# A vision tower on one core: no warming products between the projections, and the output weight's mean products moved behind the third norm

## The chip, the cores and the metric

The kernel runs on one core of one Trainium2 chip. The metric is device time in microseconds from one launch; lower is better.

## The reference, cut to what matters

Sixteen images of 36 tokens are embedded to 256 channels, pass a layer norm, a time mix block (RWKV: key, value and receptance projections, a decayed running softmax, an output projection), a channel mix block, another norm, and a quantised gated feed forward block. Around the change:

```python
def _L0_attn_ref(x, ...):
    h = layer_norm(x, ln1_w, ln1_b)
    ...
    k = xk @ Wk.T
    v = xv @ Wv.T
    sr = jax.nn.sigmoid(xr @ Wr.T)
    rwkv = sr * wkv(time_decay, time_first, k, v)
    x = x + rwkv @ Wo.T
    h = layer_norm(x, ln2_w, ln2_b)
    ...
    kk = jnp.square(jax.nn.relu(xk @ Wkey.T))
    kv = kk @ Wval.T
    x = x + jax.nn.sigmoid(xr @ Wrec.T) * kv
    return x
h = _L0_tok_ref(x, W, b)
h = h + _L0_attn_ref(_layernorm(h), ...)
h = h + _L0_ffn_ref(_layernorm(h), ...)
```

## The kernel before, in words

Channels lie on the partitions (two blocks of 128, `FB`), tokens on the free axis, in two halves of 8 images or 288 tokens (`CH`, index `c`). Everything is in float32 up to the feed forward block, whose products are in float16 with a high and a low part. Each engine has its own hand written list of steps, run strictly in that order; semaphores join the lists (`wait_ge`, `then_inc`). PSUM's eight banks are given out by hand (`TOKB`, `KB`, `OB`, `OMB` and so on).

TensorE's list around the change: `var1` finishes the first norm; `receptance_head(0, 0)` and `(0, 1)` project the first half of `xr`; `warm_heads` (L1158) issues `WARM1` = 12 warming products; `key_head(1)`, `receptance_head(1, ...)` and `value_head(1)` project the second half; `wkv_out(0)` (L1144) is the output projection of the first half; `out_means(0)` (L1194) and `half_var(1, 0)` (L1169) follow; `warm_mix` (L1161) waits for the values and issues `WARM2` = 18 warming products; then come `receptance(0)` and the channel mix (`keys`, `values`), with `wkv_out(1)`, `var2` and `out_means(1)` among them. A warming product (`warm`, L1154) multiplies the constant `mean_w` by itself, 128 columns, into a bank that nobody reads. The trace shows each float32 product as two records of a matmul.

The output weight is centred (`centre_out`, L385, `out_centre`, L788), so that the residual after `wkv_out` needs no subtraction of a mean for the second norm. The mean that was taken out is worked out apart: `out_means(c)` multiplies `wo_mean` by the result of `rwkv(c)`, ScalarE copies it from its bank to `lnr` (`out_mean`, L393), and VectorE adds it to `h` at the very end (`add_mean`, L794, after the feed forward block's last conversions). `rwkv(c)` (L765) writes its result into `xk`, which `mix(1, c, 1)` (L689) overwrites for the channel mix; that step therefore waits for `omean_done`, and `receptance(1)` and `values` wait for `omean_ready`.

VectorE's list around the change: `mix(0, 1, ...)`, `value_state(0)`, `logsig(0, 0)`, `numerator(0)`, `scaled(0)`, `rwkv(0)`, `maxima(1)`, `residual(0)`, `bonus_exponents(1)`, `exponents(1)`, `normalise(1, 0)`, `affine`, `shift`, `mix(1, 0, 0)`. ScalarE's: `quotient(0)`, `key_out(1)`, `soft_log(0, 0)`, `soft_abs(0, 1)`, `sigmoid_out(0, 0)`, then the squares and the root of the second norm.

Behind the third norm TensorE waits for it (L1349, L1350), issues 4 warming products, `spread_maxima(0)` (a transpose), `WARM4` = 8 warming products, and then `expand` (L1334), the gate projection, into banks `TILEB`.

Of the kernel before, what the change touches and what calls it, by code (L numbers as in the profile page):

```python
# [16 lines left out]
FB = D // P  # L17
# [2 lines left out]
PATCH = 3 * 16 * 16  # L20
PK = PATCH // P
WARM = 9
WARM1 = 12
WARM2 = 18
WARM3 = 3
WARM4, WARM5, WARM6 = 8, 12, 6
PIECES = 3
CH = 2
CI = IMGS // CH
# [25 lines left out]
def build(nc, patches_d, vecs_d, wtok_d, wk_d, wv_d, wr_d, wo_d, wrec_d, wkey_d, wval_d, wgate_d, wup_d,  # L55
# [3 lines left out]
    ALU = mybir.AluOpType  # L59
# [4 lines left out]
    with ctx:  # L64
# [13 lines left out]
        wk, wv, wr, wo, wrec = (sb(n, P, FB, D) for n in ("wk", "wv", "wr", "wo", "wrec"))  # L78
# [20 lines left out]
        wo_mean = sb("wo_mean", P, FB, P)  # L99
# [14 lines left out]
        dm, xk, xv, xr, tmp = (sb(n, P, CH, FB, CT) for n in ("dm", "xk", "xv", "xr", "tmp"))  # L114
# [19 lines left out]
        den = plain(10)  # L134
        ea = plain(11)
        num = plain(5)
# [14 lines left out]
        def rows(t):  # L151
# [29 lines left out]
        omean_done, omean_ready, h3_ready = sem("omean_done"), sem("omean_ready"), sem("h3_ready")  # L181
# [11 lines left out]
        h_ready, dev_ready, sq_ready, ln_ready, rstd_ready = (  # L193
            sem(n) for n in ("h_ready", "dev_ready", "sq_ready", "ln_ready", "rstd_ready"))
# [4 lines left out]
        kp_ready, v_ready, abs_ready, ea_ready, soft_ready, logsig_ready, sig_r_ready = (  # L199
            sem(n) for n in ("kp_ready", "v_ready", "abs_ready", "ea_ready", "soft_ready", "logsig_ready",  # L200
                             "sig_r_ready"))
# [5 lines left out]
        lnden_ready, quot_ready, scaled_ready, rw_ready = (  # L207
            sem(n) for n in ("lnden_ready", "quot_ready", "scaled_ready", "rw_ready"))
# [22 lines left out]
        def cols(t, c):  # L231
            return t[:, c, :, :]
# [15 lines left out]
        def bank(n, count=1):  # L248
            return ps[:, n, 0:CT] if count == 1 else ps[:, n:n + count, 0:CT]
# [7 lines left out]
        WTB = (0, 1, 4, 5, 0, 1, 0, 5, 4)  # L257
        OB, VAR2, RECB, KEYB, VALB = (4, 0), (7, 1), (4, 0), (2, 3), (6, 4)
        MEAN3, VAR3 = (6, 2), (7, 3)
        OMB = (6, 0)  # L260
        MEAN, VAR = (MEAN1, None, MEAN3), (VAR1, VAR2, VAR3)

        HALVED = ((0, 0), (1, 0), (2, 1))
# [76 lines left out]
        def _(act):  # L340
# [52 lines left out]
            def out_mean(c):  # L393
                act.wait_ge(omean_done, c + 1)
                act.activation(lnr[:, c, 1, :], bank(OMB[c]), ACT.Copy).then_inc(omean_ready, 1)

# [77 lines left out]
            gain_out(1)  # L474
            exps01(1)
            soft_log(0, 1)
            out_mean(0)
            sigmoid_out(0, 1)
            soft_abs(1, 0)
            relu(0, 0)  # L480
# [15 lines left out]
            square_hidden(0, 7)  # L496
            square(1, 1)
            rstd(1, 1)
            out_mean(1)
            soft_exp(1, 0)  # L500
            soft_log(1, 0)
            sigmoid_out(1, 0)
# [27 lines left out]
            def sigmoid_table():  # L530
                act.preload_act_table_set("sigmoid_and_others")

            sigmoid_table()

            def evacuate(dst, i, done, ready, m):
                for c in range(CH):
# [46 lines left out]
        def _(dve):  # L583
# [105 lines left out]
            def mix(n, c, j):  # L689
                dve.wait_ge(dm_ready, CH * n + c + 1)  # L690
                dst, m = (((xk, tmk), (xv, tmv), (xr, tmr)) if n == 0 else ((xr, ftmr), (xk, ftmk)))[j]
                if n == 1 and j == 1:
                    dve.wait_ge(omean_done, c + 1)
                for b in range(FB):
                    dve.scalar_tensor_tensor(imgs(dst, c, b), imgs(dm, c, b), m[:, b:b + 1],  # L695
                                             before(hn, c, b), ALU.mult, ALU.add).then_inc(mix_ready, 1)
# [68 lines left out]
            def rwkv(c):  # L765
                dve.wait_ge(quot_ready, c + 1)
                dve.wait_ge(scaled_ready, c + 1)
                dve.tensor_tensor(cols(xk, c), cols(num, c), cols(den, c), ALU.mult).then_inc(rw_ready, 1)

            def residual(c):  # L770
                dve.wait_ge(x0_ready, c + 1)
# [290 lines left out]
        def _(pe):  # L1062
            def product(dst, w, src, m, c, blocks):
                for k in range(blocks):
                    last = pe.matmul(dst, w[:, k, m * P:(m + 1) * P], src[:, c, k, :], start=(k == 0), stop=(k == blocks - 1))  # L1065
                return last
# [77 lines left out]
            def wkv_out(c):  # L1144
                if c == 0:
                    pe.wait_ge(wo_ready, FB)
                    pe.wait_ge(logsig_ready, 1)
                else:
                    pe.wait_ge(v_ready, CH)
                pe.wait_ge(rw_ready, c + 1)  # L1150
                for m in range(FB):
                    product(bank(OB[c] + m), wo, xk, m, c, FB).then_inc(o_done, 1)

            def warm(count, b):  # L1154
                for _ in range(count):
                    pe.matmul(ps[:, b, 0:P], mean_w[:, :], mean_w[:, :], start=True, stop=True)  # L1156

            def warm_heads():  # L1158
                warm(WARM1, 6)

            def warm_mix():  # L1161
                pe.wait_ge(v_ready, CH)
                warm(WARM2, 1)

            def half_mean(dst, src, c, b):
                return pe.matmul(dst, mean_w[:, :], src[:, c, b, :], start=(b == 0),  # L1166
# [27 lines left out]
            def out_means(c):  # L1194
                if c == 0:
                    pe.wait_ge(wo_mean_ready, FB)
                    pe.wait_ge(ln_ready, 2 * CH)
                    pe.wait_ge(kp_ready, CH)
                else:
                    pe.wait_ge(dev_ready, CH + 2)  # L1200
                for k in range(FB):
                    last = pe.matmul(bank(OMB[c]), wo_mean[:, k, :], xk[:, c, k, :],
                                     start=(k == 0), stop=(k == FB - 1))
                last.then_inc(omean_done, 1)

# [9 lines left out]
            def receptance(c):  # L1215
                if c == 0:
                    pe.wait_ge(dma["in_wrec"], 16)
                else:
                    pe.wait_ge(omean_ready, CH)
                    pe.wait_ge(ln_ready, 3 * CH)  # L1220
                pe.wait_ge(mix_ready, 3 * FB * CH + 2 * FB * c + FB)
                project(wrec, xr, RECB, rec_done, c)
# [12 lines left out]
            def values(c, m, k0=0, k1=HK):  # L1235
                if c == 0:
                    pe.wait_ge(dma["in_wval"], 16)
                    pe.wait_ge(omean_ready, 1)
                    pe.wait_ge(ln_ready, 2 * CH + 1)
                else:  # L1240
                    pe.wait_ge(logsig_ready, CH + 1)
                for k in range(k0, k1):
                    if m == 0 and k < ACT_SQ[c]:
                        pe.wait_ge(hid_ready, sum(ACT_SQ[:c]) + k + 1)
                    elif m == 0:
                        pe.wait_ge(hid_dve_ready, HK * c - sum(ACT_SQ[:c]) + k - ACT_SQ[c] + 1)
                    last = pe.matmul(bank(VALB[c] + m), wval[:, k, m * P:(m + 1) * P],  # L1247
                                     hidden[:, k, c * CT:(c + 1) * CT], start=(k == 0), stop=(k == HK - 1))
                if k1 == HK:
                    last.then_inc(val_done, 1)  # L1250
# [19 lines left out]
            var1()  # L1270
            receptance_head(0, 0)
            receptance_head(0, 1)
            warm_heads()
            key_head(1)
            receptance_head(1, 0)
            receptance_head(1, 1)
            value_head(1)
            wkv_out(0)
            out_means(0)
            half_var(1, 0)  # L1280
            warm_mix()
            receptance(0)
            keys(0, 0, 5)
            values(0, 0, 0, 4)
# [1 line left out]
            wkv_out(1)  # L1286
            values(0, 0, 4, 8)
            var2()
            out_means(1)
            values(0, 1, 0, 8)  # L1290
            receptance(1)
            keys(1, 0, 4)
# [12 lines left out]
            def spread_maxima(i):  # L1305
                pe.wait_ge(mx1_ready, i + 1)
                if i == 0:
                    pe.wait_ge(dev_ready, 3 * CH)
                    pe.wait_ge(ident_ready, 1)
                else:  # L1310
                    pe.wait_ge(top_ready, i)
                pe.transpose(ps[:, MXB, 0:P], mx1[:, i:i + 1].to_broadcast([P, P]), ident[:, :])\  # L1312
                    .then_inc(mxb_done, 1)
# [20 lines left out]
            def expand(w, done, ready, ns, before_ready=None):  # L1334
                for n in ns:
                    m, c = divmod(n, CH)
                    if 2 <= n < 6 and before_ready is None:
                        pe.wait_ge(wt_lo_ready, n + 1)
                    if n < 6 and before_ready is not None:
                        pe.wait_ge(before_ready, CH * FK - 6 + n + 1)  # L1340
                    if n >= 6:
                        pe.wait_ge(ready, n - 5)
                    lo_ready = xlo_ready if m == 0 and w is wgate else None
                    if lo_ready is not None:
                        pe.wait_ge(xhi_ready, c + 1)
                    split_product(bank(TILEB[n % 6]), w, tokens(x_hi), tokens(x_lo), range(FB), m, c, True, True, lo_ready, c + 1)\
                        .then_inc(done, 1)

            pe.wait_ge(dev_ready, 3 * CH)  # L1349
            pe.wait_ge(ln_ready, 4 * CH)  # L1350
            warm(4, 2)
            spread_maxima(0)
            warm(WARM4, 2)
            pe.wait_ge(wt_lo_ready, 3)
            expand(wgate, gate_done, gate_ready, range(CH * FK))
# [68 lines left out]
```

## Time and profile before

| | |
|---|---|
| median of 2 runs | 155.29 us (155.14 to 155.44) |
| the profiled execution | 155.46 us |
| its span, first to last instruction | 153.7 us |
| mean granted clock of TensorE | 0.956 of full |
| TensorE busy | 129.6 us (84%) |
| VectorE busy | 125.6 us (82%) |
| ScalarE busy | 80.8 us (53%) |
| GpSimd busy | 22.3 us (15%) |

All rows and windows count from the start of the span. Busy shares are means over stages with different limits. PE is TensorE's matmuls, DVE is VectorE, ACT is ScalarE; L12 is line 12 of the kernel.

### The profile page before, as it was taken

How to read it: one execution, taken by the hardware profiler on the slowest of the kernel's cores; microseconds unless marked ns; L12 is line 12 of the kernel's file. 1: busy time of each engine (PE TensorE's matmuls, PEld its weight loads, DVE VectorE, ACT ScalarE, POOL GpSimd, SP SyncE). 2: the span in 40 equal slices, each digit the busy share in tenths (PEclk: the TensorE clock that was granted, in tenths of full speed). 3: DMA queues.
4: the chain of work that ended last, by engine and by line, in shares of the span. 5: the costliest groups of instructions: out<-in, count | busy, mean ns of one | idle time of the engine just before them, and what ended most of it. 6: DMA issues, size and time to landing. Idle time of an engine off the chain costs nothing.

```text
span 153.7 us, 1990 instructions
## 1 busy us (share of the span) xinstructions
PE 129.6 (84%) x699; PEld 102.8 (67%) x699; DVE 125.6 (82%) x240; ACT 80.8 (53%) x154; POOL 22.3 (15%) x35
## 2 busy tenths in 40 slices
PE   7997999929699899999999998799999055638992
PEld 7864777926379677777777767668777035537771
DVE  0307999999799999589996989996679967999973
ACT  3012455926438367462688019736679597944400
POOL 3000000000000000000000000000049979750000
PEclk9999999999999999999999999999999855895999
DMA  5999990000000000000000000000000000000004
GB/s 156 366 415 411 423 397 7 0 0 0 2 0 0 4 2 0 0 0 0 0 0 4 0 0 0 0 0 6 0 0 0 0 0 4 0 0 0 0 0 154
DMA packets 3176, 9.03 MB, mean 59 GB/s; under 512 B 480, under 2 KB 992, under 8 KB 2912
## 3 DMA queue, kind: packets, MB, share of 16 engines
q1 hardware_dynamic: 3024, 8.91, 15.1%
q8 instruction: 5, 0.08, 0.2%
q10 hardware_dynamic: 144, 0.01, 0.1%
q14 instruction: 3, 0.02, 0.1%
HBM read 8.34 MB, written 0.59 MB: 58 GB/s over the span
## 4 chain that ended last, share of the span: by engine, by line
PE 61%; DVE 22%; POOL 7%; ACT 5%; issue 4%; DVEq 0%; POOLq 0%; ACTq 0%
PE ps L1065 21%; PE ps L1247 10%; PE ps L1156 4%; PE ps L1326 4%; PE ps L1331 4%; PE ps L1327 4%; PE ps L1083 4%; PE ps L1074 4%; POOL arena L312 3%; DVE mx L1007 3%; PE ps L1166 2%; POOL arena L320 2%; DVE arena L1011 2%; POOL arena L325 2%; DVE ffn_lo L633 2%
## 5 line engine op out<-in xcount | busy, mean ns | idle before, releaser
L1156 PE MATMUL ps<-mean_w 128*128 128x128 f32 x144 | 21.6, 314 | 3.7 <-POOL arena L336 1.4
L1156 PEld LDWEIGHTS ps<-mean_w 128*128 128x128 f32 x144 | 20.7, 227 | 4.6 <-POOL arena L336 1.8
L312 POOL TENSOR_SCALAR arena<-arena,fac 128x576 int16<-128x576 f32 x5 | 5.9, 1178 | 111.4 <-DVE fac L930 111.4
L1247 PE MATMUL ps<-front,wval 128*128 128x288 f32 x64 | 16.2, 406 | 0.0
L1065 PE MATMUL ps<-xk,wkey 128*128 128x288 f32 x64 | 16.0, 406 | 0.0
L538 ACT ACTIVATE arena<-ps,wrow 128x288 f32<-128x288 f32 x24 | 11.5, 498 | 7.1 <-PE ps L1331 7.1
L1065 PEld LDWEIGHTS ps<-xk,wkey 128*128 128x128 f32 x64 | 12.2, 190 | 3.4
L1247 PEld LDWEIGHTS ps<-front,wval 128*128 128x128 f32 x64 | 12.2, 190 | 3.4
L1326 PE MATMUL ps<-x_hi,ffn_hi 128*128 128x288 f16 x48 | 12.8, 286 | 0.3 <-DVE x_hi L948 0.3
L1327 PE MATMUL ps<-x_hi,ffn_lo 128*128 128x288 f16 x48 | 12.7, 286 | 0.0
L1312 PE MATMUL ps<-ident,mx 128*128 128x128 f32 x5 | 2.1, 414 | 10.4 <-DVE mx L911 10.3
L1331 PE MATMUL ps<-x_lo,ffn_hi 128*128 128x288 f16 x48 | 9.8, 286 | 0.0
L443 ACT ACTIVATE front<-ps 128x288 f32<-128x288 f32 x16 | 6.6, 410 | 4.3 <-PE ps L1065 4.3
L1312 PEld LDWEIGHTS ps<-ident,mx 128*128 128x128 f32 x5 | 0.8, 162 | 11.7 <-DVE mx L911 11.7
L436 ACT ACTIVATE ffn_hi<-ps 128x512 f16<-128x512 f32 x9 | 4.8, 587 | 6.1 <-PE ps L1140 6.1
L349 ACT ACTIVATE h<-ps,vecs 128x288 f32<-128x288 f32 x3 | 1.5, 500 | 10.7 <-PE ps L1074 6.9
L1326 PE MATMUL ps<-arena,ffn_hi 128*128 128x288 f16 x24 | 7.0, 291 | 0.0
L956 DVE TENSOR_REDUCE mx<-arena 128x1 f32<-128x576 f32 x6 | 4.5, 753 | 3.0 <-ACT arena L538 2.9
L1327 PE MATMUL ps<-arena,ffn_lo 128*128 128x288 f16 x24 | 6.9, 286 | 0.0
L1331 PE MATMUL ps<-arena,ffn_hi 128*128 128x288 f16 x24 | 6.9, 286 | 0.0
L1065 PE MATMUL ps<-xk,wk 128*128 128x288 f32 x16 | 4.4, 415 | 2.8 <-DVE xk L695 2.8
L1074 PE MATMUL ps<-front 128*128 128x288 f32 x24 | 6.2, 415 | 0.0
(163 smaller groups left out, 309.6 us busy)
## 6 DMA issues: line engine op xcount, KB each, us to landing
wkey<-wkey_dram SPq DMA_DIRECT2D x1, 1024.0 KB, 10.4
wval<-wval_dram SPq DMA_DIRECT2D x1, 1024.0 KB, 12.4
front<-patches_dram SPq DMA_DIRECT2D x3, 288.0 KB, 4.4
front<-patches_dram SPq DMA_DIRECT2D x1, 864.0 KB, 7.8
front<-wtok_dram SPq DMA_DIRECT2D x3, 256.0 KB, 3.9
ffn_raw<-wgate_dram SPq DMA_DIRECT2D x1, 768.0 KB, 6.2
ffn_raw<-wup_dram SPq DMA_DIRECT2D x1, 768.0 KB, 13.8
ffn_raw<-wdown_dram SPq DMA_DIRECT2D x1, 768.0 KB, 15.2
```

What stands on the lines that cost most here:

```text
L312: pool.tensor_scalar(dst[:, m, :], src[:, m, :], fac[:, i:i + 1], 0.0, ALU.mult, ALU.add)\
L436: act.activation(flat[:, g * 512:(g + 1) * 512], ps[:, WTB[g], :], ACT.Copy)\
L443: act.activation(hidden[:, m, c * CT:(c + 1) * CT], bank(KEYB[m % 2]), ACT.Relu)\
L538: act.activation(dst[:, m, c * CT:(c + 1) * CT], bank(TILEB[(CH * m + c) % 6]), ACT.Copy, scale=wrow[:, i, m:m + 1]).then_inc(ready, 1)
L1065: last = pe.matmul(dst, w[:, k, m * P:(m + 1) * P], src[:, c, k, :], start=(k == 0), stop=(k == blocks - 1))
L1074: last = pe.matmul(bank(TOKB[0] + m), wtok[:, k, m * P:(m + 1) * P], patches[:, 0, k, :], start=(k == 0), stop=(k == PK - 1))
L1083: last = pe.matmul(bank(TOKB[c] + m), wtok[:, k, m * P:(m + 1) * P], patches[:, c, k, :], start=(k == 0), stop=(k == PK - 1))
L1156: pe.matmul(ps[:, b, 0:P], mean_w[:, :], mean_w[:, :], start=True, stop=True)
L1247: last = pe.matmul(bank(VALB[c] + m), wval[:, k, m * P:(m + 1) * P], hidden[:, k, c * CT:(c + 1) * CT], start=(k == 0), stop=(k == HK - 1))
L1326: pe.matmul(dst, w[0][:, k, ws], hi(k, c), start=start and k == ks[0], stop=False)
L1327: pe.matmul(dst, w[1][:, k, ws], hi(k, c), start=False, stop=False)
L1331: last = pe.matmul(dst, w[0][:, k, ws], lo(k, c), start=False, stop=stop and k == ks[-1])
```

## The change

The two blocks of warming products and their functions go. `rwkv` writes into `tmp` rather than `xk`, and `wkv_out` and `out_means` read it there, so the waits that guarded `xk` go. `out_means(0)` and `out_means(1)` move behind the third norm, around `spread_maxima(0)`, into other banks (`OMB`); the first warming block there goes and `WARM4` falls from 8 to 3. ScalarE's two copies move behind the load of the sigmoid table, and `expand` waits for them before its second output tile.

```diff
--- before.py
+++ after.py
@@ -20,10 +20,8 @@
 PATCH = 3 * 16 * 16
 PK = PATCH // P
 WARM = 9
-WARM1 = 12
-WARM2 = 18
 WARM3 = 3
-WARM4, WARM5, WARM6 = 8, 12, 6
+WARM4, WARM5, WARM6 = 3, 12, 6
 PIECES = 3
 CH = 2
 CI = IMGS // CH
@@ -257,7 +255,7 @@
         WTB = (0, 1, 4, 5, 0, 1, 0, 5, 4)
         OB, VAR2, RECB, KEYB, VALB = (4, 0), (7, 1), (4, 0), (2, 3), (6, 4)
         MEAN3, VAR3 = (6, 2), (7, 3)
-        OMB = (6, 0)
+        OMB = (7, 3)
         MEAN, VAR = (MEAN1, None, MEAN3), (VAR1, VAR2, VAR3)
 
         HALVED = ((0, 0), (1, 0), (2, 1))
@@ -474,7 +472,6 @@
             gain_out(1)
             exps01(1)
             soft_log(0, 1)
-            out_mean(0)
             sigmoid_out(0, 1)
             soft_abs(1, 0)
             relu(0, 0)
@@ -496,7 +493,6 @@
             square_hidden(0, 7)
             square(1, 1)
             rstd(1, 1)
-            out_mean(1)
             soft_exp(1, 0)
             soft_log(1, 0)
             sigmoid_out(1, 0)
@@ -531,6 +527,8 @@
                 act.preload_act_table_set("sigmoid_and_others")
 
             sigmoid_table()
+            for c in range(CH):
+                out_mean(c)
 
             def evacuate(dst, i, done, ready, m):
                 for c in range(CH):
@@ -689,8 +687,6 @@
             def mix(n, c, j):
                 dve.wait_ge(dm_ready, CH * n + c + 1)
                 dst, m = (((xk, tmk), (xv, tmv), (xr, tmr)) if n == 0 else ((xr, ftmr), (xk, ftmk)))[j]
-                if n == 1 and j == 1:
-                    dve.wait_ge(omean_done, c + 1)
                 for b in range(FB):
                     dve.scalar_tensor_tensor(imgs(dst, c, b), imgs(dm, c, b), m[:, b:b + 1],
                                              before(hn, c, b), ALU.mult, ALU.add).then_inc(mix_ready, 1)
@@ -765,7 +761,7 @@
             def rwkv(c):
                 dve.wait_ge(quot_ready, c + 1)
                 dve.wait_ge(scaled_ready, c + 1)
-                dve.tensor_tensor(cols(xk, c), cols(num, c), cols(den, c), ALU.mult).then_inc(rw_ready, 1)
+                dve.tensor_tensor(cols(tmp, c), cols(num, c), cols(den, c), ALU.mult).then_inc(rw_ready, 1)
 
             def residual(c):
                 dve.wait_ge(x0_ready, c + 1)
@@ -1149,18 +1145,11 @@
                     pe.wait_ge(v_ready, CH)
                 pe.wait_ge(rw_ready, c + 1)
                 for m in range(FB):
-                    product(bank(OB[c] + m), wo, xk, m, c, FB).then_inc(o_done, 1)
+                    product(bank(OB[c] + m), wo, tmp, m, c, FB).then_inc(o_done, 1)
 
             def warm(count, b):
                 for _ in range(count):
                     pe.matmul(ps[:, b, 0:P], mean_w[:, :], mean_w[:, :], start=True, stop=True)
-
-            def warm_heads():
-                warm(WARM1, 6)
-
-            def warm_mix():
-                pe.wait_ge(v_ready, CH)
-                warm(WARM2, 1)
 
             def half_mean(dst, src, c, b):
                 return pe.matmul(dst, mean_w[:, :], src[:, c, b, :], start=(b == 0),
@@ -1194,12 +1183,8 @@
             def out_means(c):
                 if c == 0:
                     pe.wait_ge(wo_mean_ready, FB)
-                    pe.wait_ge(ln_ready, 2 * CH)
-                    pe.wait_ge(kp_ready, CH)
-                else:
-                    pe.wait_ge(dev_ready, CH + 2)
                 for k in range(FB):
-                    last = pe.matmul(bank(OMB[c]), wo_mean[:, k, :], xk[:, c, k, :],
+                    last = pe.matmul(bank(OMB[c]), wo_mean[:, k, :], tmp[:, c, k, :],
                                      start=(k == 0), stop=(k == FB - 1))
                 last.then_inc(omean_done, 1)
 
@@ -1216,7 +1201,6 @@
                 if c == 0:
                     pe.wait_ge(dma["in_wrec"], 16)
                 else:
-                    pe.wait_ge(omean_ready, CH)
                     pe.wait_ge(ln_ready, 3 * CH)
                 pe.wait_ge(mix_ready, 3 * FB * CH + 2 * FB * c + FB)
                 project(wrec, xr, RECB, rec_done, c)
@@ -1235,7 +1219,6 @@
             def values(c, m, k0=0, k1=HK):
                 if c == 0:
                     pe.wait_ge(dma["in_wval"], 16)
-                    pe.wait_ge(omean_ready, 1)
                     pe.wait_ge(ln_ready, 2 * CH + 1)
                 else:
                     pe.wait_ge(logsig_ready, CH + 1)
@@ -1270,15 +1253,12 @@
             var1()
             receptance_head(0, 0)
             receptance_head(0, 1)
-            warm_heads()
             key_head(1)
             receptance_head(1, 0)
             receptance_head(1, 1)
             value_head(1)
             wkv_out(0)
-            out_means(0)
             half_var(1, 0)
-            warm_mix()
             receptance(0)
             keys(0, 0, 5)
             values(0, 0, 0, 4)
@@ -1286,7 +1266,6 @@
             wkv_out(1)
             values(0, 0, 4, 8)
             var2()
-            out_means(1)
             values(0, 1, 0, 8)
             receptance(1)
             keys(1, 0, 4)
@@ -1334,6 +1313,8 @@
             def expand(w, done, ready, ns, before_ready=None):
                 for n in ns:
                     m, c = divmod(n, CH)
+                    if n == 1 and before_ready is None:
+                        pe.wait_ge(omean_ready, CH)
                     if 2 <= n < 6 and before_ready is None:
                         pe.wait_ge(wt_lo_ready, n + 1)
                     if n < 6 and before_ready is not None:
@@ -1348,8 +1329,9 @@
 
             pe.wait_ge(dev_ready, 3 * CH)
             pe.wait_ge(ln_ready, 4 * CH)
-            warm(4, 2)
+            out_means(0)
             spread_maxima(0)
+            out_means(1)
             warm(WARM4, 2)
             pe.wait_ge(wt_lo_ready, 3)
             expand(wgate, gate_done, gate_ready, range(CH * FK))
```

## Rows read from the trace of the kernel before

**Rows 1.** The page: shares of the chain by engine, and the granted clock in 40 slices
```profile
PEclk9999999999999999999999999999999855895999
...
PE 61%; DVE 22%; POOL 7%; ACT 5%; issue 4%; DVEq 0%; POOLq 0%; ACTq 0%
```

**Rows 2.** The chain in order of time, from 36 to 82 us: start us, us, what
```profile
36.63 2.19 PE ps L1065 x8
...
44.52 0.97 PE ps L1202 x4
...
50.86 0.14 issue
51.00 7.03 PE ps L1065 x28
...
67.32 0.97 PE ps L1202 x4
...
72.17 9.70 PE ps L1065 x40
```

**Rows 3.** TensorE's timeline, 26 to 47 us: start us, us, instruction
```profile
26.65 2.10 PE L1065 MATMUL ps<-xr,wr 128*128 128x288 f32 x8
28.59 2.84 PE L1156 MATMUL ps<-mean_w 128*128 128x128 f32 x24
34.24 2.18 PE L1065 MATMUL ps<-xk,wk 128*128 128x288 f32 x8 [2.81 <-DVE xk L695]
...
46.30 4.18 PE L1156 MATMUL ps<-mean_w 128*128 128x128 f32 x36
```

**Rows 4.** Four windows: stretch, us, busy by engine, then granted clock, DMA share, GB/s
```profile
121.00:122.00 1.00, 0.00 (x0) 0.00 (x0) 1.00 (x3) 0.33 (x1) 1.00 (x2) 0.80 0.00 0
131.00:132.00 1.00, 0.45 (x3) 0.05 (x1) 0.93 (x4) 1.00 (x3) 0.60 (x1) 0.58 0.00 0
138.00:139.00 1.00, 0.00 (x0) 0.00 (x0) 0.96 (x4) 0.00 (x0) 0.00 (x0) 0.84 0.00 0
142.00:143.00 1.00, 1.00 (x10) 0.75 (x8) 1.00 (x3) 1.00 (x3) 0.00 (x0) 0.96 0.00 0
```

**Rows 5.** TensorE's timeline, 122 to 142 us, pause before in brackets
```profile
122.89 0.47 PE L1312 MATMUL ps<-ident,mx 128*128 128x128 f32 x1 [3.68 <-DVE mx L911]
124.50 1.62 PE L1156 MATMUL ps<-mean_w 128*128 128x128 f32 x6 [1.14 <-DVE mx L990]
128.42 0.47 PE L1312 MATMUL ps<-ident,mx 128*128 128x128 f32 x1 [2.30 <-DVE mx L911]
...
139.01 0.47 PE L1312 MATMUL ps<-ident,mx 128*128 128x128 f32 x1 [3.19 <-DVE mx L911]
139.27 2.77 PE L1156 MATMUL ps<-mean_w 128*128 128x128 f32 x12
```

**Rows 6.** VectorE's timeline, 40 to 72 us
```profile
40.17 0.76 DVE L763 TENSOR_TENSOR arena<-arena 128x576 f32<-128x576 f32 x1 [0.24 <-ACT arena L415]
...
46.65 0.75 DVE L716 TENSOR_TENSOR arena<-arena 128x576 f32<-128x576 f32 x1
47.51 0.76 DVE L670 TENSOR_TENSOR xv<-dev,lnr 128x576 f32<-128x576 f32 x1
...
70.76 0.95 DVE L695 SCALAR_TENSOR_TENSOR xr<-dm,vecs,hn 128x288 f32<-128x288 f32 x2
```

**Rows 7.** ScalarE's timeline, 45 to 102 us
```profile
45.05 0.44 ACT L357 ACTIVATE sq<-dev 128x288 f32<-128x288 f32 x1 [0.32 <-DVE dev L774]
...
97.52 1.28 ACT L531 ACT_TABLE_LOAD   x1
101.52 0.50 ACT L538 ACTIVATE arena<-ps,wrow 128x288 f32<-128x288 f32 x1 [2.71 <-PE ps L1331]
```

**Rows 8.** TensorE's timeline, 98 to 101 us
```profile
98.52 1.95 PE L1156 MATMUL ps<-mean_w 128*128 128x128 f32 x16
100.53 0.28 PE L1326 MATMUL ps<-x_hi,ffn_hi 128*128 128x288 f16 x1
```

## The prediction, made before the change was run

> **What bounds the kernel now.** I read the chain that ended last first. Its shares [rows 1] put 61% of the span on TensorE and 22% on VectorE, but over the whole kernel they say little, because the change touches two stages with different limits. In order of time the same chain [rows 2] separates them. Up to 51 us it goes from engine to engine: TensorE's receptance products (36.63, 2.19 us), two steps of ScalarE, VectorE's `scaled` and `rwkv`, then `wkv_out(0)` and the mean product `out_means(0)` (44.52, 0.97 us). From 51.00 on TensorE itself is the chain: 28 products in 7.03 us with no pause, and so on to 90 us, `out_means(1)` among them (67.32, 0.97 us).
>
> The second view is TensorE's own instructions around the two places of the change [rows 3]. The 12 warming products (24 records, 2.84 us) fill time in which nothing else can be issued: the key projection of the second half starts at 34.24 after 2.81 us of waiting for VectorE. The 18 of `warm_mix` (36 records from 46.30, 4.18 us) end at 50.48, and the next projection starts at 51.00, when VectorE delivers its input. So neither block delays anything; as work they are free to remove. What they do is keep TensorE from standing idle, so the third view is the granted clock. It is full in every slice but some of the last ones [rows 1], and there the one-microsecond rows date the steps [rows 4]: a mean of 0.80 in 121 to 122 is a fall to half at 121.60, 0.58 in 131 to 132 a return at 131.84, 0.84 a fall at 138.68, 0.96 a return at 142.08. (At half, the clock is 1.2 GHz; at full, 2.4.) Beside them stand TensorE's pauses [rows 5]: 3.68 us before 122.89, with the fall 2.39 us into it; 3.19 us before 139.01, with the fall 2.86 us into it. The pause of 2.81 us [rows 3] brought no fall. The returns came 3.42 us after work restarted at 128.42 and 3.07 us after the restart at 139.01; work at 124.50, followed by another pause, had brought none.
>
> **First pause, behind `warm_heads`.** Without the 12 products TensorE's last work ends at 26.65 + 2.10 = 28.75 and the key projection starts at 34.24 [rows 3]: 5.49 us idle, where 3.19 were enough for a fall. I take it that the clock is at half when the projection starts. Price of half: 24 records of a warming product took 2.84 us at full clock, 118 ns each [rows 3]; 12 took 2.77 us at half, 231 ns each [rows 5]. In a stretch of t us at half, t x (1 - 118/231) = 0.49 t is lost. The restart is dense, like the one at 139.01, so I take its 3.07 us: 1.5 us lost (1.7 with 3.42). All of it falls inside the key projection, whose 2.18 us become more than 3.4. The receptance products behind it start at 36.63, while the key products ended at 34.24 + 2.18 = 36.42, so 0.21 us is absorbed and 1.3 us remains. It is passed on: `scaled(0)` at 40.17 waited 0.24 us for the ScalarE step that follows those products [rows 6], and everything on VectorE is queued behind it. The term is **+1.3 us**. Ends: -0 if the clock holds; 7.3 us at half (124.50 to 131.84, the longest time from a restart to a return) would lose 3.6 us less the slack, 3.4.
>
> **`out_means(0)` off the chain.** It stood between `wkv_out(0)` and the two variance products, 0.97 us [rows 2]. The second variance product needs ScalarE's square, done at 45.05 + 0.44 = 45.49 [rows 7], and `out_means(0)` ended at 44.52 + 0.97 = 45.49; so without it only the first variance product, 0.49 us, leaves the path. VectorE cannot use all of that: `normalise(1, 0)` ran at 47.51, and the instruction ahead of it in the queue takes until 46.65 + 0.75 = 47.40 [rows 6]. The wait for the square root is replaced by VectorE's own queue. I take **-0.15 us**, with ends 0 and -0.49.
>
> **Second pause, behind `warm_mix`.** The last variance product now ends at about 46.0 (plus the shift) and `receptance(0)` starts at about 50.85: 4.85 us idle, again more than both pauses with a fall. The same dense restart follows, and this time nothing absorbs it, since from 51.00 TensorE is the chain [rows 2]: 0.49 x 3.07 = **+1.5 us**. Ends: 0, and 0.49 x 7.3 = 3.6.
>
> **`out_means(1)` off the chain.** Its 0.97 us would let `values(0, 1)` end at 72.17 - 0.97 = 71.20 rather than 72.17 [rows 2]. But `receptance(1)` then waits for VectorE's `xr`, ready at 70.76 + 0.95 = 71.71 [rows 6], and starts at 71.85, with the 0.14 us of issue that stood between VectorE and TensorE at 50.86 [rows 2]. A start after a pause is dearer: 28 products took 7.03 us, 251 ns each, against 40 in 9.70, 242 ns each [rows 2], about 0.24 us of filling. 71.85 + 0.24 is 0.08 us before 72.17: **-0.1 us**, ends 0 and -0.97.
>
> **The moved products and the rest.** Behind the third norm two mean products (0.97 us each) take the place of the 4 + 8 warming products (the 8 are 16 records from 98.52 to 100.47 [rows 8]); with the three warming products left, 0.97 + 0.71 = 1.68 us stands behind the transpose, less than the 1.95 us before. The first scaled product is set by VectorE at 100.53, so nothing is late. Two ScalarE copies are queued behind the load of the sigmoid table (97.52 to 98.80), and ScalarE then had nothing to do until 101.52 [rows 7]; the second copy ends near 100.2, ahead of the second output tile, which now waits for it. Cost 0; if the cover failed, one copy late, about 0.4 us. The copies, the waits on `omean_done` and `omean_ready` and the write into `tmp` instead of `xk` in the middle of the kernel are off the path (0 either way, at most 0.4 us). No DMA moves and no queue of SyncE or GpSimd is passed.
>
> **Sum**, against the profiled execution of 155.46 us (span 153.7 and 1.8 around it; the median of the runs is 155.29): 155.46 + 1.3 - 0.15 + 1.5 - 0.1 = 158.0 us, slower by 1.7%.
>
> One rule changes this sum little. The Trainium skill, "TensorE: Matmul & The Clock Gate", section "What's actually happening", says the penalty of a ramp of the clock is under 1% of a typical kernel's span. By that, two ramps would cost under 3.1 us together and the time would stay under 158.3; the rows give 2.8 for the two.
>
> **Rivals.**
> *The clock holds in both pauses.* Then both blocks were idle filling, only the two small gains remain, and the time is 155.46 - 0.25 = 155.2, no slower. For it: 2.81 us idle brought no fall. Against: 3.19 and 3.68 did, and these pauses are longer. It is decided by the granted clock at the restart near 34 us. 7%.
> *Only the first pause lets the clock fall.* The second is shorter by 0.6 us and moves with the first delay. 155.46 + 1.3 - 0.25 = 156.5. The rows, with falls 2.4 and 2.9 us into a pause, speak against it. 9%.
> The Trainium skill, same page, section "Seeing it yourself", shows a run in which the clock fell 5.2 us after the last product; by that the first pause would just have a fall and the second none. The traces here do not agree, with 2.39 and 2.86 us.
> *A late fall goes away.* With later work on another beat the fall at 138.68 may not come. Its 12 warming records took 2.77 us at half [rows 5] and would take 12 x 0.118 = 1.4 at full; of the 1.35 I count 1.0, as VectorE's input is not far ahead: 157.0. For it: the fall came only 0.3 us before the pause ended. Against: the pause itself is not changed. 14%.
> *The half clock lasts longer.* Work at 124.50 did not bring the clock back, and each restart here has a short pause soon behind it. With 5.5 us at half in each, 2.7 - 0.2 and 2.7 us are lost: 155.46 + 5.2 - 0.25 = 160.4. 16%.
>
> **How the numbers follow.** My forecast, both falls with a return after 3.1 to 3.4 us, has 52%; its own range is 157.3 to 158.7. The remaining 2% is for what I do not see. A measurement of this kernel can tell about 2%, that is 3.1 us, from no change: 158.4 divides "same" from "slower". A third of the forecast's 52% lies above it (0.17), with nearly all of the longer half clock (0.15): slower 0.32. The rest of the forecast, the late fall, the single fall and most of the held clock are the same: 0.65. Faster by 2% (152.2) has no mechanism here: 0.03. The range from 155.8 to 160.2 leaves out the held clock and the worst of the long half clock.
>
> **What would show it.** Right: granted clock 0.50 in 34 to 37 us, the key projection near 3.7 us instead of 2.18, `scaled(0)` near 41.5; again 0.50 for about 3 us from 52, after which full; `receptance(1)` starting after a short wait for VectorE; the first scaled product still set by VectorE. Wrong: a clock of 1.00 throughout 28 to 56 us (the held clock), one fall alone, or half clock beyond 4 us after a restart.

## The result, and the profile after

The changed kernel takes 160.23 us (median of 11 runs, 159.40 to 161.65) against 155.70 us for the kernel before (10 runs): a ratio of 1.0298, 95% interval 1.0257 to 1.0338. Ratios here and below leave out executions that ran disturbed, so they are not always the quotient of the medians. The forecast was 158.0 with a range from 155.8 to 160.2, so the direction and the place were right, the size was not. The profiled execution of the changed kernel took 160.45 us, with a span of 158.7.

The first view of it is the page: TensorE's busy tenths and the granted clock in 40 slices (the clock answers to [rows 1]).

```profile
PE   7996999419954399999899998879999344656993
...
PEclk9999999985899569999999999999999955795999
```

The clock now has two valleys in the first half, where it was full in every slice before. The windows of one microsecond date their edges; the columns are those of [rows 4], the granted clock stands third from the right.

```profile
34.00:35.00 1.00, 0.06 (x1) 0.09 (x1) 1.00 (x3) 0.00 (x0) 0.00 (x0) 0.63 0.00 0
41.00:42.00 1.00, 1.00 (x6) 0.79 (x5) 0.96 (x3) 0.00 (x0) 0.00 (x0) 0.96 0.00 0
51.00:52.00 1.00, 0.00 (x0) 0.00 (x0) 0.96 (x3) 1.00 (x2) 0.00 (x0) 0.66 0.00 0
58.00:59.00 1.00, 1.00 (x5) 0.75 (x4) 0.96 (x2) 0.65 (x1) 0.00 (x0) 0.92 0.00 0
```

Read as in the prediction, a fall at 34.26, a return at 41.08, a fall at 51.32, a return at 58.16. TensorE's timeline shows what it did meanwhile (start us, us, instruction, pause before in brackets; the projections answer to [rows 3]):

```profile
27.35 2.10 PE L1061 MATMUL ps<-xr,wr 128*128 128x288 f32 x8
34.94 4.18 PE L1061 MATMUL ps<-xk,wk 128*128 128x288 f32 x8 [5.49 <-DVE xk L691]
38.91 3.19 PE L1061 MATMUL ps<-xr,wr 128*128 128x288 f32 x8
41.94 2.10 PE L1061 MATMUL ps<-xv,wv 128*128 128x288 f32 x8
...
54.12 4.17 PE L1061 MATMUL ps<-xr,wrec 128*128 128x288 f32 x8 [4.53 <-DVE xr L691]
```

The pause behind the first receptance products is the 5.49 us that was worked out, and the key projection runs wholly at half clock, 4.18 us instead of 2.18. But half clock does not end inside it: the receptance products behind it still need 3.19 us. From the restart at 34.94 to the return at 41.08 it is 6.14 us, twice what the prediction took; behind the second pause 54.12 to 58.16, 4.04 us.

The chain that ended last carries these through (start us, us, what; it answers to [rows 2]):

```profile
34.94 7.17 PE ps L1061 x16
...
43.46 0.77 DVE arena L759
...
54.12 9.02 PE ps L1061 x28
...
76.97 9.94 PE ps L1061 x40
86.91 0.48 PE ps L1181 x2
...
103.18 0.15 DVE mx L907
...
155.96 0.52 DVE x L1053
```

Two rows of the chain of the kernel before, behind those of [rows 2]:

```profile
98.14 0.16 DVE mx L911
...
150.98 0.52 DVE x L1057
```

Line by line against the chain of before: `scaled(0)` at 43.46 stood at 40.17, 3.29 us later, of which 0.70 was there before the pause, in the embedding (see the last section), so the first pause costs **2.59**. `receptance(0)` at 54.12 stood at 51.00, 3.12 later: **-0.17** for `out_means(0)`. Its 28 products take 9.02 us instead of 7.03: **+1.99**. From there the lag is 5.12 us, and at 86.91, where the 40 products ended at 81.87 before, 5.04: **-0.08** for `out_means(1)`. The step to the first transpose's maximum, 103.18 against 98.14, is 5.04 later too; the last instruction, 155.96 against 150.98, is 4.98 later, and the spans differ by 5.0. So 0.70 + 2.59 - 0.17 + 1.99 - 0.08 = 5.03, the whole difference between the two executions, 4.99; without the 0.70, which belongs to the execution, 4.33, near the 4.5 us between the medians.

### The profile page after: what moved, and what is told of

The parts are those of the page before. It is cut to its first block, busy times and chain, and to the rows that moved or that the text cites. A ratio compares the mean times of both kernels' runs of the same rounds, so it can differ in the third digit from the quotient of the medians.

```text
span 158.7 us, 1830 instructions
## 1 busy us (share of the span) xinstructions
PE 127.0 (80%) x621; PEld 97.2 (61%) x621; DVE 125.6 (79%) x240; ACT 81.0 (51%) x154; POOL 22.4 (14%) x35
## 4 chain that ended last, share of the span: by engine, by line
PE 60%; DVE 23%; POOL 7%; ACT 5%; issue 4%; DVEq 0%; POOLq 0%; ACTq 0%
PE ps L1061 25%; PE ps L1230 7%; PE ps L1152 4%; PE ps L1305 4%; PE ps L1070 4%; PE ps L1310 4%; PE ps L1306 4%; PE ps L1079 4%; POOL arena L310 3%; DVE mx L1003 3%; POOL arena L318 2%; PE ps L1155 2%; DVE arena L1007 2%; POOL arena L323 2%; DVE ffn_lo L631 2%
## 5 line engine op out<-in xcount | busy, mean ns | idle before, releaser
L1152 PE MATMUL ps<-mean_w 128*128 128x128 f32 x66 | 12.3, 360 | 3.7 <-POOL arena L334 1.4
L1152 PEld LDWEIGHTS ps<-mean_w 128*128 128x128 f32 x66 | 11.6, 268 | 4.5 <-POOL arena L334 1.8
L1061 PE MATMUL ps<-xk,wk 128*128 128x288 f32 x16 | 6.4, 560 | 5.5 <-DVE xk L691 5.5
L1061 PE MATMUL ps<-xr,wrec 128*128 128x288 f32 x16 | 6.3, 559 | 5.2 <-DVE xr L691 5.2
L1061 PEld LDWEIGHTS ps<-xk,wk 128*128 128x128 f32 x16 | 4.0, 260 | 7.4 <-issue 6.2
L1061 PEld LDWEIGHTS ps<-xr,wrec 128*128 128x128 f32 x16 | 4.0, 260 | 7.2 <-issue 6.0
L1070 PE MATMUL ps<-front 128*128 128x288 f32 x24 | 6.9, 449 | 0.0
```

What stands on the lines that cost most here:

```text
L1070: last = pe.matmul(bank(TOKB[0] + m), wtok[:, k, m * P:(m + 1) * P], patches[:, 0, k, :], start=(k == 0), stop=(k == PK - 1))
```

## The experiments

Each label is one kernel; a ratio is to the kernel before, on the same chip (its medians there are 155.78 to 155.92 us). "Clock theory" in the expectations is the account above: the loss is the half clock behind the two pauses. What a pause costs in a trace is reckoned as there: for the first, how late `scaled(0)` is less how late the key projection starts, and for the second, the time of the 28 products less 7.03 us.

**e1_heads_back.** The first block back in the changed kernel:

```diff
             receptance_head(0, 1)
+            warm_heads()
             key_head(1)
```

> The changed kernel with the 12 products of warm_heads back. Clock theory: the first pause is filled, no fall before the key projection, and the 2.6 us go that scaled(0) came late in the trace after; the second pause keeps its 2.0: about 157.6 us. Rival (the loss comes from the moved mean products or from tmp in place of xk): no more than 0.3 us less than the changed kernel, about 160. Two views of the half clock behind the second pause: if its length depends on the instant at which work restarts, it differs from the 4.04 us of the trace after (anything from 3 to 7); if on the kind of work behind the restart, it is 4.0 again.

Measured: 158.04 us (4 runs), 1.0174 (1.0112 to 1.0237). The first pause brought no fall. So the clock theory's 157.6 is met within 0.5 us and the rival is out. TensorE's timeline and the windows of e1_heads_back:

```profile
50.46 4.18 PE L1063 MATMUL ps<-xr,wrec 128*128 128x288 f32 x8 [4.53 <-DVE xr L693]
```

```profile
49.00:50.00 1.00, 0.00 (x0) 0.00 (x0) 0.96 (x3) 0.14 (x1) 0.00 (x0) 0.58 0.00 0
55.00:56.00 1.00, 1.00 (x4) 0.71 (x3) 1.00 (x2) 0.32 (x1) 0.00 (x0) 0.50 0.00 0
```

Behind the second pause the clock fell at 49.16 and returned at 56.00 (the next window shows 1.00); work had restarted at 50.46, so 5.54 us at half clock, not 4.04, in front of the same products.

**e2_mix_back.** The other block instead:

```diff
             half_var(1, 0)
+            warm_mix()
             receptance(0)
```

> The changed kernel with the 18 products of warm_mix back. Clock theory: the second pause is filled, its 2.0 us go: about 158.2 us, the first fall stays. Rival (move or tmp): about 160. Half clock behind the first pause: by the instant, different from 6.14 us; by the kind of work, 6.1 again.

Measured: 157.34 us (4 runs), 1.0094 (1.0069 to 1.0119), 0.9 below the expected 158.2. TensorE's timeline and the windows of e2_mix_back:

```profile
34.56 4.18 PE L1063 MATMUL ps<-xk,wk 128*128 128x288 f32 x8 [5.49 <-DVE xk L693]
```

```profile
33.00:34.00 1.00, 0.00 (x0) 0.00 (x0) 1.00 (x3) 0.00 (x0) 0.00 (x0) 0.75 0.00 0
40.00:41.00 1.00, 1.00 (x5) 0.81 (x4) 0.97 (x2) 0.00 (x0) 0.00 (x0) 0.84 0.00 0
```

No fall in the second pause; in the first one at 33.50, a return at 40.32, and work from 34.56: 5.76 us at half clock. The 0.9 us are found in the trace, of an execution of 157.50 us: against the trace after, the embedding is 0.38 us shorter, the first pause costs 2.40 instead of 2.59, and the end of the kernel is 0.38 shorter, because its late half clock did not come (see e5). The two blocks give back 160.23 - 158.04 = 2.2 and 160.23 - 157.34 = 2.9 us, 5.1 together, and both at once (the next run) 4.9: the terms add up, though their split is not that of the one trace after.

**e3_move_only.** Both blocks back, so that the mean products' move stands alone.

> The changed kernel with both warming blocks back: the move of the mean products alone. Clock theory with the prediction's two small terms: 0.25 us under the kernel before, about 155.4 against 155.7, same within noise. Rival (the move costs): 2 to 4 us slower than before.

Measured: 155.36 us (10 runs), 0.9982 (0.9948 to 1.0017). The move costs nothing. Its gain of 0.25 us is smaller than the interval, but the traces show it: relative to the chain before, the lag changes by about -0.17 and -0.08 us at the same two places in e1, e3 and e6, and by less than 0.02 in e4, which leaves the mean products where they were. The profiled execution, of 157.29 us, held something else. TensorE's timeline and the windows of e3_move_only:

```profile
29.44 2.84 PE L1154 MATMUL ps<-mean_w 128*128 128x128 f32 x24
35.09 3.61 PE L1063 MATMUL ps<-xk,wk 128*128 128x288 f32 x8 [2.81 <-DVE xk L693]
```

```profile
34.00:35.00 1.00, 0.00 (x0) 0.00 (x0) 1.00 (x4) 0.00 (x0) 0.00 (x0) 0.78 0.00 0
```

Here the clock fell, at 34.56, in the very pause of 2.81 us that [rows 3] show without a fall, and the key projection took 3.61 us; at `scaled(0)`, which ran at 42.24, that is 42.24 - 40.17 - (35.09 - 34.24) = 1.22 us. So 12 products do not guard that pause in every execution.

**e4_no_warm_only.** The kernel before without the two blocks, the mean products in their old places.

```diff
-            warm_heads()
             key_head(1)
...
-            warm_mix()
             receptance(0)
```

> The kernel before without the two warming blocks, the mean products where they were. Clock theory: both falls, as in the changed kernel, and the move's 0.25 us missing: about 160.4. Here the second pause is shorter by about 0.5 us (4.4), so that its fall is less sure: down to 158.4 in an execution without it. Rival (the move costs): about 155.7, as before.

Measured: 160.55 us (4 runs, 157.87 to 161.37), 1.0198 (1.0110 to 1.0287). The blocks alone make the loss, though the four runs are spread widely and the interval is wide. TensorE's timeline and the windows of e4_no_warm_only (an execution of 161.37 us):

```profile
53.69 3.87 PE L1065 MATMUL ps<-xr,wrec 128*128 128x288 f32 x8 [4.53 <-DVE xr L695]
```

```profile
53.00:54.00 1.00, 0.31 (x1) 0.30 (x2) 1.00 (x3) 0.00 (x0) 0.00 (x0) 0.97 0.00 0
57.00:58.00 1.00, 1.00 (x5) 0.77 (x4) 0.96 (x3) 0.41 (x1) 0.00 (x0) 0.82 0.00 0
```

The second pause is 4.53 us, not 4.4, and here its fall comes at 53.94, 0.25 us behind the restart, with a return at 57.36. The two pauses cost 2.39 and 1.69 us, 4.1 together; 1.5 us more than before stand at the end of the kernel (see e5).

**e5_same_again.** The changed kernel, not edited, for a second trace.

> The changed kernel, unchanged, profiled once more. If the length of the half clock depends on the instant at which work restarts, the lengths behind the two pauses differ from 6.14 and 4.04 us of the first execution, anywhere from about 3 to 7, and the time differs by half of the difference. If they are set by the work, both come out the same within 0.2 us.

Measured: 160.62 us. TensorE's timeline and the windows of e5_same_again:

```profile
34.14 4.18 PE L1061 MATMUL ps<-xk,wk 128*128 128x288 f32 x8 [5.49 <-DVE xk L691]
38.11 2.79 PE L1061 MATMUL ps<-xr,wr 128*128 128x288 f32 x8
...
52.92 3.97 PE L1061 MATMUL ps<-xr,wrec 128*128 128x288 f32 x8 [4.53 <-DVE xr L691]
```

```profile
32.00:33.00 1.00, 0.00 (x0) 0.00 (x0) 1.00 (x1) 0.00 (x0) 0.00 (x0) 0.83 0.00 0
39.00:40.00 1.00, 1.00 (x4) 0.72 (x3) 0.39 (x1) 0.58 (x2) 0.00 (x0) 0.76 0.00 0
49.00:50.00 1.00, 0.00 (x0) 0.00 (x0) 1.00 (x2) 1.00 (x3) 0.00 (x0) 0.86 0.00 0
56.00:57.00 1.00, 1.00 (x5) 0.75 (x4) 0.97 (x3) 0.07 (x1) 0.00 (x0) 0.72 0.00 0
```

A fall at 32.66, a return at 39.48, a fall at 49.72, a return at 56.56: 5.34 us at half clock behind the first restart and 3.64 behind the second, where the first trace had 6.14 and 4.04. The pauses, 5.49 and 4.53, are the same to the hundredth. Same instructions, same pauses, other lengths: what is left of the half clock at a restart depends on the instant at which the fall came, 1.48 and 3.20 us ahead of the restart here, 0.68 and 2.80 in the first trace. In all four, fall to return is 6.82 to 6.84 us.

Half of the difference would be 0.6 us less time, but the execution took 160.62 us, 0.17 more than the first. The end of the 40 products did come 1.40 us earlier, 0.80 of it in the embedding and 0.6 by the shorter half clock. The end of the kernel took it back. From the chain and the windows of e5_same_again:

```profile
75.57 9.94 PE ps L1061 x40
...
156.13 0.52 DVE x L1053
```

```profile
141.00:142.00 1.00, 0.00 (x0) 0.00 (x0) 1.00 (x3) 0.00 (x0) 0.00 (x0) 0.94 0.00 0
148.00:149.00 1.00, 1.00 (x7) 0.68 (x6) 1.00 (x3) 0.00 (x0) 0.00 (x0) 0.65 0.00 0
```

From the end of the 40 products to the last instruction it is 156.13 - 85.51 = 70.62 us here, 155.96 - 86.91 = 69.05 in the first trace and 150.98 - 81.87 = 69.11 in the kernel before. The late half clock around the last transpose makes the difference: it lasted from 141.88 to 148.70 here, and from 143.48 to 146.90 there. In e4, e6 and e8, whose edits leave the end of the kernel alone, it also lasted 6.8 us, and the stretch took 70.57 to 70.63; in e1 and e3 it lasted 3.4 us, and the stretch took 69.40 and 69.11; in e2 it did not come, and the stretch took 68.67. So one execution can differ from another by 2 us in a place that no edit touched, and a time, of one execution or of four, has to be read together with a trace.

**e8_half_dose.** Half of each block in the changed kernel:

```diff
-WARM1 = 12
-WARM2 = 18
+WARM1 = 6
+WARM2 = 9
```

> The changed kernel with half of each warming block back, 6 and 9 products: pauses of about 4.1 and 2.4 us instead of 5.5 and 4.5. If any pause above 3.2 us brings the fall and shorter ones seldom do: the first term stays (2.6), the second goes mostly: about 158.0. If the cost goes with the length of the pause: half of the 4.6 us, about 157.8 with both falls seen in the trace, each restart shorter at half clock. The granted clock at the two restarts tells them apart.

Measured: 159.98 us (4 runs), 1.0270 (1.0236 to 1.0305). Neither view is met: by the medians, half the products bring back almost nothing of the 4.5 us. TensorE's timeline and the windows of e8_half_dose:

```profile
28.50 1.50 PE L1154 MATMUL ps<-mean_w 128*128 128x128 f32 x12
34.15 4.18 PE L1063 MATMUL ps<-xk,wk 128*128 128x288 f32 x8 [4.15 <-DVE xk L693]
...
52.76 3.87 PE L1063 MATMUL ps<-xr,wrec 128*128 128x288 f32 x8 [2.48 <-DVE xr L693]
```

```profile
32.00:33.00 1.00, 0.00 (x0) 0.00 (x0) 1.00 (x1) 0.00 (x0) 0.00 (x0) 0.66 0.00 0
39.00:40.00 1.00, 1.00 (x5) 0.76 (x4) 0.38 (x1) 0.59 (x2) 0.00 (x0) 0.93 0.00 0
52.00:53.00 1.00, 0.24 (x1) 0.27 (x2) 1.00 (x3) 0.00 (x0) 0.00 (x0) 0.90 0.00 0
56.00:57.00 1.00, 1.00 (x5) 0.70 (x5) 0.96 (x3) 0.33 (x1) 0.00 (x0) 0.89 0.00 0
```

The first pause, 4.15 us, still has its fall, at 32.32, with 4.99 us at half clock behind the restart. The second, only 2.48 us, has one as well: at 52.80, just after the restart, with a return at 56.22. In this trace, of an execution of 160.32 us, the pauses cost 2.02 and 1.69 us, 3.7 together against 4.6 in the first trace of the changed kernel and 4.0 in e5; 1.5 us of its time are the longer late half clock. The cost does not go with the length of the pause: 2.48 us cost 1.69 where 4.53 cost 1.99 and 1.79. Once the fall comes, the price is whatever is left of the half clock.

**e6_heads_22.** The move alone with the first pause filled to its end:

```diff
-WARM1 = 12
+WARM1 = 22
```

> The move alone, with 22 warming products in the first pause instead of 12, which end about 0.4 us ahead of the key projection. In the trace of the move alone the clock fell in the 2.81 us left by 12 products, and the key projection ran at half for 2.9 us. If such falls come in some executions of the kernel before too, this one is never above it: about 155.0 us against 155.7, its slow executions (157 and more) gone. If 12 products are enough: 155.4, no difference from the move alone.

Measured: 155.38 us (12 runs, 154.76 to 156.68), 0.9989 (0.9958 to 1.0020). The ratio cannot be told from 1, so the expected gain of 0.7 us is not shown. The highest run is 156.68; among the 23 runs of the kernel before beside it the highest is 158.28, and five lie above 157.9. That fits occasional falls in the 2.81 us pause, and the mean granted clock of those five, 0.934 or 0.935, is below that of the other 18 (0.943 to 0.956). But such a fall cost 1.2 us in e3, and the five lie 2.2 to 2.5 above the median; the longer late half clock, 1.5 us, would make up the rest. No execution of that kernel above 157 us was traced, so this stays argued.

**e7_tail_filled, e9_tail_short, e10_tail_even.** On top of e6, the pauses of the feed forward block are filled. e9 leaves `WARM3` at 3; e10 sets it to 9 and puts four more products behind the third transpose.

```diff
-WARM3 = 3
-WARM4, WARM5, WARM6 = 3, 12, 6
+WARM3 = 12
+WARM4, WARM5, WARM6 = 3, 22, 6
...
+            warm(13, 7)
             spread_maxima(2)
...
             weights(6, 9)
+            warm(8, 7)
             pe.wait_ge(prod_pool_ready, 1)
```

> The kernel of the run before with the pauses of the feed forward block filled too: 13 warming products ahead of the third transpose, 12 for 3 behind its successor, 8 behind the last transposed weights, 22 for 12 ahead of the last transpose. Clock theory: no fall from 119 us on, the last transpose and the 6 products behind it run at full clock, and the first down product starts with VectorE's first converted tile, 1.0 us sooner; the transposes give 0.3 more: about 153.8 us. If the fills themselves get in the way (the last transpose queued behind 22 products): 155 or above.

> The kernel with the filled tail, but 3 warming products again instead of 12 ahead of the fourth transpose, where in that trace 12 of them at half clock took 4.54 us on the chain and made the transpose 0.6 us late. If that was the price: about 154.6 us. If the shorter block lets the clock fall again in the next pause and the end is slow: 155.3 or more.

> The filled tail with 4 more warming products behind the third transpose (none of them waits) and 9 instead of 12 behind the wait that follows. If the two gaps of 0.78 and 1.28 us there brought the fall at 125.22: no fall any more, the 9 at full clock take 2.1 us and are out of the way: about 154.3 us. If the fall comes all the same, 9 at half take 4.2 us and the transpose is 0.2 us late: about 155.0.

Measured: e7 155.20 us (12 runs), 0.9959 (0.9935 to 0.9983); e9 154.78 us (7 runs), 0.9929 (0.9904 to 0.9955); e10 154.98 us (12 runs), 0.9962 (0.9941 to 0.9983). e7 falls short of 153.8. Its timeline of TensorE shows why:

```profile
122.84 0.32 PE L1302 MATMUL ps<-ident,mx 128*128 128x128 f32 x1 [0.78 <-DVE mx L909]
124.44 4.54 PE L1154 MATMUL ps<-mean_w 128*128 128x128 f32 x24 [1.28 <-DVE mx L988]
128.82 0.27 PE L1302 MATMUL ps<-ident,mx 128*128 128x128 f32 x1
```

The clock fell at 125.22, 0.78 us after the 12 products had begun, and they kept the transpose behind them waiting: 128.82 - 122.84 = 5.98 us after the transpose before it, 5.53 in the kernel before [rows 5]. Filling costs time when it stands ahead of chain work at half clock. With the two remedies, e9 meets its 154.6 within 0.2: its trace has a fall at 125.12 as well, but the clock returns at 131.94 and is full at the last transpose. In e10's trace the granted clock does not fall, but its median is 0.7 above the 154.3 that was expected. The end of e10's timeline:

```profile
138.71 0.32 PE L1302 MATMUL ps<-ident,mx 128*128 128x128 f32 x1 [0.96 <-DVE mx L909]
138.87 1.50 PE L1154 MATMUL ps<-mean_w 128*128 128x128 f32 x12
140.85 0.30 PE L1316 MATMUL ps<-arena,ffn_hi 128*128 128x288 f16 x1 [0.48 <-DVE arena L1038]
```

From the last transpose to the first down product it is 2.14 us, against 3.03 before (139.01 to 142.04), and the product now waits for VectorE. Only half of these 0.9 us reaches the end: from the end of the 40 products to the last instruction it is 68.65 us, against 69.11 before and 68.67 in e2; the third down product starts at 141.35, 0.5 us behind the first, when VectorE's next step is done. All three versions lie below the kernel before, by 0.4 to 0.7% with intervals that leave out 1; e9 has the lowest median, 3.4% below the changed kernel (154.78 / 160.23). Between e9 and e10 the runs do not decide.

## Why the prediction was wrong, point by point

*What bounds the two stages.* Right: the lag of each pause came through whole, on the first by way of the receptance products and `scaled(0)`, on the second on TensorE itself.

*Both pauses bring a fall.* Right, with pauses of 5.49 and 4.53 us; forecast were 5.49 and 4.85. (The first variance product does not follow at once: TensorE waits 0.27 us for ScalarE's square ahead of it, so the pause begins 0.3 us later than reckoned.) The rival in which the clock holds, and the one with a fall in the first pause alone, are out in both traces. By the Trainium skill's example, "TensorE: Matmul & The Clock Gate", section "Seeing it yourself", a fall 5.2 us after the last product, the second pause would have kept its clock; here the fall came 1.73 and 1.33 us after the last product (the pauses began at 54.12 - 4.53 = 49.59 and 52.92 - 4.53 = 48.39, the falls came at 51.32 and 49.72).

*The length of half clock behind a restart.* This is the step that failed: "The restart is dense, like the one at 139.01, so I take its 3.07 us". The term was mis-sized: 6.14 and 5.34 us behind the first pause, 4.04 and 3.64 behind the second, with 5.54, 5.76 and 4.99 in e1, e2 and e8. At 0.49 of those times, the first term is 0.49 x 6.14 = 3.0 and measured 2.59 behind the slack (forecast 1.3), the second 2.0 and measured 1.99 (forecast 1.5). The price of half clock was right, and the prediction's own sign of being wrong, half clock beyond 4 us behind a restart, is there.

The time to the return was counted from the restart; in the traces it goes with the fall. Behind restarts with dense work, fall to return was 6.82 to 6.84 us where the fall came 0.68 to 3.20 us ahead of the restart, and 3.40 to 3.42 where it came close to it (0.33 ahead in [rows 4], 0.53 ahead in e3, 0.04 behind in e8, 0.25 behind in e4). The 3.07 us were taken from the shortest spell on the page (138.68 to 142.08), one whose fall came only 0.33 us before work restarted. The other spell, 121.60 to 131.84, was read as an effect of sparse work. e5 shows that a long time at half clock needs no sparse work: TensorE did not pause behind the restart at 34.14 until well after the return at 39.48. That spell was also longer than it was read: counted from the first work behind the fall, the transpose at 122.89 [rows 5], it left 8.95 us at half clock, not the 7.3 of the prediction's upper ends.

The rival with the longer half clock named the longer time and 160.4 us; the "short pause soon behind" each restart that it gave as a reason did not occur. Its number is in part luck: it had 2.5 and 2.7 us for the pauses, where 2.59 and 1.99 were measured. And the range ended at 160.2, below this rival's own 160.4, so that it left out more than "the worst" of it.

*The slack of the first pause.* Forecast 0.21; 3.0 less 2.59 leaves about 0.4. Besides the pause of 0.21 us, the receptance products lose their dearer start: their first 8 records took 2.19 us behind that pause [rows 2], and 1.95 in the first half, where no pause stood ahead of them.

*The two mean products.* Right: -0.15 and -0.1 forecast, -0.17 and -0.08 in the trace, for the reasons given (VectorE's own queue, then VectorE's `xr`). e3 finds no cost of the move: its ratio is 0.9982, with 1.0017 at the upper end.

*The moved products and the tail.* Right: 5.04 us of lag ahead of the third norm's end and the same behind the first transpose. The late fall did not go away in the changed kernel (143.48 to 146.90); in e5 it lasted longer, which no rival had, and cost 1.5 us. Its removal was reckoned at 1.0 us and gives less than half of that at the end of the kernel: 69.11 - 68.67 = 0.44 in e2, 69.11 - 68.65 = 0.46 in e10.

*The ramp rule.* The Trainium skill, "TensorE: Matmul & The Clock Gate", section "What's actually happening", puts the penalty of a ramp under 1% of a typical kernel's span; by an estimate from that, two ramps would stay under 3.1 us. Measured, they took 2.59 + 1.99 = 4.6 us. The measurement decides.

## What to carry to other kernels

A pause that is hidden for every other engine can still be charged to the products behind it, because the clock stays down after work restarts. Price that from all spells of half clock that a trace shows, the longest included, and not from the one that looks most alike: one execution catches one instant. A filling does not pay by its length: 12 and 18 products, which left 2.81 and 0.5 us of the pauses open, gave back the whole loss in most executions, while 6 and 9, which left 4.15 and 2.48 us, gave back 0.25 us by the medians and 0.3 to 0.9 in the traces. And it must not stand in front of work on the chain when the clock may already be down. Before two executions are compared, look at what differs between them where nothing was edited: here the embedding (0.8 us) and the late half clock (2 us).

## What the runs showed of the hardware that was not expected

The length of half clock behind a restart is not set by the instructions: 6.14 and 5.34 us behind the first pause in two traces of one kernel, 4.04 and 3.64 behind the second, and 5.54 behind that second pause in e1. A pause of 2.81 us passed at full clock in one execution and had a fall in another, and one of 2.48 us was followed by a fall 0.04 us behind its end. In e7 the clock fell 0.78 us into a block of products, with pauses of only 0.78 and 1.28 us ahead of it; in e10 pauses of up to 1.68 us brought no fall.

At the start of a span the record of the granted clock says 1.00, but the 18 warming records there take 4.21 us, 234 ns each, the price of half clock; 24 such records later take 2.84 us. How long this first stretch lasts varies as well: the same 18 records took 3.67 us in e6. From the chains before and after:

```profile
5.34 5.52 PE ps L1074 x22
```

```profile
5.34 6.21 PE ps L1070 x22
```

These are the embedding records behind it, and their 0.69 us are the 0.70 by which the changed kernel's trace was late ahead of the first edited line. They are no part of the change: e5, the same kernel, reached that line 0.80 us earlier than the trace after.
